# The opening of a graph-attention kernel reordered: weight chunks, first scores ahead of v, low parts on another engine

**Profile.** The page is one execution under the profiler, slowest core; times in us unless marked ns, Lnnn a source line. Parts: engine busy times, 40 slices in busy tenths (PEclk is TensorE's granted clock), DMA queues, the critical chain, the costliest instruction groups (busy, mean ns, idle before and its releaser), DMA issues.

```text
span 618.3 us, 15133 instructions
## 1 busy us (share of the span) xinstructions
PE 589.4 (95%) x4818; PEld 537.1 (87%) x4818; DVE 469.2 (76%) x1576; ACT 403.8 (65%) x1222; POOL 475.1 (77%) x423
## 2 busy tenths in 40 slices
PE   8799999999999999999999999999999999999555
PEld 7789999999898999989899998989999899999543
DVE  3476777787878788787878878887887977778753
ACT  5787666678666667866666786666678666667400
POOL 1898788878788887878888787888978788897521
PEclk9999999999999999999999999999999999999788
DMA  7045556665556566656556655655666565556543
GB/s 251 31 98 148 143 159 158 165 160 153 147 156 157 156 164 161 155 145 156 157 157 163 163 151 146 159 157 156 163 169 148 148 156 154 163 134 155 138 117 102
DMA packets 70295, 93.07 MB, mean 151 GB/s; under 512 B 10496, under 2 KB 66176, under 8 KB 70272
## 3 DMA queue, kind: packets, MB, share of 16 engines
q1 hardware_dynamic: 70272, 92.78, 57.2%
HBM read 29.82 MB, written 12.58 MB: 69 GB/s over the span
## 4 chain that ended last, share of the span: by engine, by line
PE 89%; POOL 4%; SPq 2%; DVE 2%; DMA 1%; issue 1%; ACT 0%; POOLq 0%
PE bank_s L231 63%; PE bank_c L295 15%; PE bank_s L277 11%; SPq L190 2%; DMA wv_raw<-wv_dram 1%; POOL qk_lo L616 1%; POOL probs L604 1%; DVE probs L473 1%; POOL xT_lo L587 1%; POOL wf_lo L593 0%; POOL wv_lo L593 0%; DMA probsT<-blocks 0%; DVE blocks L493 0%; SPq L174 0%; DVE ctx_lo L485 0%
## 5 line engine op out<-in xcount | busy, mean ns | idle before, releaser
L604 POOL TENSOR_TENSOR probs<-probs,inv 128x512 f32<-128x512 f32 x192 | 195.9, 1041 | 93.9 <-DVE inv L480 93.9
L378 ACT ACTIVATE probs<-probs,least 128x256 f32<-128x256 f32 x384 | 190.8, 499 | 14.5 <-DVE least L473 14.4
L473 DVE CUSTOM_DVE_ANT_0 probs<-bank_s,mask 128x256 f32<-128x256 f32 x384 | 140.3, 414 | 38.6 <-PE bank_s L277 38.6
L493 DVE STREAM_TRANSPOSE blocks<-probs 128x512 f32<-128x512 f32 x192 | 133.7, 701 | 36.4 <-POOL probs L604 36.4
L616 POOL TENSOR_TENSOR qk_lo<-qk,qk_hi 128x512 fp32r<-128x512 f32 x96 | 128.6, 1353 | 12.3 <-ACT qk_hi L401 12.2
L414 ACT COPY v<-bank_s 128x384 f32<-128x384 f32 x64 | 27.6, 482 | 154.8 <-PE bank_c L295 151.4
L295 PE MATMUL bank_c<-probsT,v 128*64 128x256 f32 x768 | 92.1, 390 | 5.0 <-DMA probsT<-blocks 5.0
L231 PE MATMUL bank_s<-xT_hi,wq_hi 128*128 128x256 f32 x288 | 84.0, 293 | 4.0 <-POOL xT_lo L587 1.5
L295 PEld LDWEIGHTS bank_c<-probsT,v 128*64 128x64 f32 x768 | 53.3, 139 | 37.4 <-issue 9.6
L231 PE MATMUL bank_s<-xT_hi,wk_hi 128*128 128x256 f32 x288 | 80.8, 281 | 0.0
L231 PE MATMUL bank_s<-xT_lo,wk_hi 128*128 128x256 f32 x288 | 80.7, 280 | 0.0
(11 more groups left out here) (57 smaller groups left out, 1425.7 us busy)
## 6 DMA issues: line engine op xcount, KB each, us to landing
probsT<-blocks SPq DMA_DIRECT2D x512, 96.0 KB, 2.1
xT_raw<-xT_dram SPq DMA_DIRECT2D x32, 384.0 KB, 3.2
resid<-x_dram SPq DMA_DIRECT2D x32, 384.0 KB, 4.6
out_dram<-y SPq DMA_DIRECT2D x32, 384.0 KB, 5.0
adj_in<-adj_dram SPq DMA_DIRECT2D x32, 64.0 KB, 2.8
wv_raw<-wv_dram SPq DMA_DIRECT2D x1, 576.0 KB, 6.8
wf_raw<-wf_dram SPq DMA_DIRECT2D x1, 576.0 KB, 7.8
wq_raw<-wq_dram SPq DMA_DIRECT2D x1, 384.0 KB, 5.3
```

Of the source, the lines that this page charges most:

```text
L378: e = act.activation(probs[:, h, j, :], probs[:, h, j, :], ACT.Exp, bias=least[:, h, j:j + 1], scale=-1.0, accum_out=total[:, h, j:j + 1])
L473: m = dve.tensor_tensor_reduce(probs[:, h, j, :], bank_s[h][:, j * T:(j + 1) * T], mask[par][:, j, :], -SCALE, LEAST_START, ALU.add, ALU.m ...
L493: t = dve.transpose(blocks[par][:, :, :, h].rearrange("p k r j b -> p j (k r) b"), probs[:, h].rearrange("p j (m a) -> p j m a", a=BLOCK))
L604: pool.tensor_tensor(probs[:, h], probs[:, h], inv[:, h, :].unsqueeze(2).to_broadcast((P, J, T)), ALU.mult).then_inc(probs_done[h], 1)
```

**Timings so far.**

| what | value |
|---|---|
| median of 3 runs | 619.98 us (619.88 to 621.79) |
| profiled execution: its time | 620.09 us |
| profiled execution: span | 618.3 us |
| TensorE matmul busy | 589.4 us (95%) |
| VectorE / ScalarE / GpSimd busy | 469.2 / 403.8 / 475.1 us (76 / 65 / 77%) |
| the chain that ended last | PE 89%, GpSimd 4%, DMA queue 2%, VectorE 2% |
| one exponential of 128x256 (ScalarE), and the read of its row sum | 499 ns, 188 ns |
| one division 128x512 and one low part of q and k 128x512 (GpSimd) | 1041 ns, 1353 ns |

**Reference program.**

```python
q = _heads(seq_inputs @ Wq + bq)
k = _heads(seq_inputs @ Wk + bk)
v = _heads(seq_inputs @ Wv + bv)
scores = jnp.einsum('bhqd,bhkd->bhqk', q, k) / np.sqrt(HEAD_SIZE)
bias = jnp.where(graph_mask, 0.0, NEG)[:, None]
probs = jax.nn.softmax(scores + bias, axis=-1)
ctx = jnp.einsum('bhqk,bhkd->bhqd', probs, v)
ctx = ctx.transpose(0, 2, 1, 3).reshape(seq_inputs.shape[0], seq_inputs.shape[1], H)
return ctx @ Wf + bf
...
x = _layernorm(x + _L0_gnn_ref(x, ..., adj), axis=-1)
```

**Modification.** The weights of q and k come in three chunks of 128 columns each, q and k in turn. TensorE projects q and k chunk by chunk, then does the scores of chunks 0 and 1 of batch 0, half of v, the scores of chunk 2 and the other half of v; the first v goes to the banks of the context. VectorE makes the first low parts of q and k, the high part of the v weight and the low part of the last weight; GpSimd keeps the low part of the v weight. ScalarE does the six heads' exponentials of batch 0 ahead of the outputs of q and k of batch 1, and the high part of the last weight behind them. The order of the first DMAs is changed, and 19 warming matmuls stand in place of 12.

```diff
-WARMING = 12
+WARMING = 19
...
-FIRST, OTHERS, ALL = slice(0, P), slice(P, H), slice(0, H)
-PARTS = [("q", FIRST), ("k", FIRST), ("q", OTHERS), ("k", OTHERS), ("v", ALL), ("f", ALL)]
+
+PARTS = [(kind, slice(c * P, (c + 1) * P)) for c in range(C) for kind in "qk"]
+PARTS += [("v", slice(0, H)), ("f", slice(0, H))]
+V_PART, F_PART = 2 * C, 2 * C + 1
...
@@ sync
             load_w(0)
             load_xT(0, 0)
             load_w(1)
-            sp.dma_start(bcol[:], bias_cols).then_inc(bcol_in, 16)
             load_w(2)
             load_w(3)
             load_w(4)
+            sp.dma_start(bcol[:], bias_cols).then_inc(bcol_in, 16)
+            load_w(5)
+            load_w(V_PART)
+            load_xT(1, 1)
             load_adj(0, 0)
             sp.dma_start(bf_rows[:], bf.to_broadcast((P, H))).then_inc(bf_in, 16)
-            load_xT(1, 1)
-            load_w(5)
+            load_w(F_PART)
...
@@ tensor: project_v
-                product3(bank_s[3 + j][:, 0:H],
+                to = bank_c[:, j * 512:j * 512 + H] if isinstance(n, int) and n == 0 else bank_s[3 + j][:, 0:H]
+                product3(to,
...
@@ tensor: scores
+                v_here = not isinstance(s, int) or s > 0
                 if c == 1:
                     wait(pe, qk_out_done[2], s + 1)
-                    wait(pe, v_done[0], s + 1)
+                    if v_here:
+                        wait(pe, v_done[0], s + 1)
...
@@ tensor: shift_product
-                pe.wait_ge(w_in[5], 16)
+                pe.wait_ge(w_in[F_PART], 16)
+
+                pe.wait_ge(v_done[1], 1)
...
@@ tensor: opening
-                pe.wait_ge(w_hi_done, 1)
-                project("q", 0, 0, gates=[(x_hi_done, 1), (qk_lo_done, 1), (x_lo_done, 1)])
-                pe.wait_ge(qk_lo_done, 2)
+                pe.wait_ge(qk_w_hi_done, 1)
+                project("q", 0, 0, gates=[(x_hi_done, 1), (qk_w_lo_done, 1), (x_lo_done, 1)])
+                pe.wait_ge(qk_w_lo_done, 2)
                 project("k", 0, 0).then_inc(qk_mm[0], 1)
-                pe.wait_ge(qk_lo_done, 3)
-                project("q", 1, 0)
-                pe.wait_ge(qk_lo_done, 4)
-                project("k", 1, 0).then_inc(qk_mm[1], 1)
-                project("q", 2, 0)
-                project("k", 2, 0).then_inc(qk_mm[2], 1)
-                project_v(0, 0, 0, gates=[(w_hi_done, 5), (x_lo_done, 1), (vf_lo_done, 1)])
+                for c in range(1, C):
+                    pe.wait_ge(qk_w_lo_done, 2 * c + 1)
+                    project("q", c, 0)
+                    pe.wait_ge(qk_w_lo_done, 2 * c + 2)
+                    project("k", c, 0).then_inc(qk_mm[c], 1)
+                scores(0, 0)
+                scores(0, 1)
+                project_v(0, 0, 0, gates=[(v_w_hi_done, 1), (x_lo_done, 1), (v_w_lo_done, 1)])
+                scores(0, 2)
                 project_v(0, 1, 0)
...
@@ scalar: opening
-                for i in range(5):
-                    high(i)
+                for i in range(2 * C):
+                    high(i, qk_w_hi_done)
                 act.wait_ge(bcol_in, 16)
                 for c in range(C):
                     qk_out(0, c)
                     qk_high(0, c)
-                high(5)
+                x_high(1, 1)
+
+                for h in range(4):
+                    exps(0, h)
+                copy_v(0, 0, 0)
+                exps(0, 4)
+                exps(0, 5)
+                copy_v(0, 1, 0)
+                for c in range(C):
+                    qk_out(1, c)
+                    qk_high(1, c)
+                    if c == 0:
+                        x_high(2, 0)
                 for j in range(J):
-                    copy_v(0, j, 0)
-                x_high(1, 1)
+                    copy_v(1, j, 1)
+                high(F_PART, f_w_hi_done)
 
             def slot(s, par, after):
+                if isinstance(s, int) and s == 0:
+                    return
...
@@ vector
+            def first_qk_low(c):
+                dve.wait_ge(qk_hi_done[c], 1)
+                dve.tensor_tensor(qk_lo[:, c], qk[:, c], qk_hi[:, c].bitcast(F32), ALU.subtract
+                                  ).then_inc(qk_done[c], 1)
...
@@ vector: opening
-                for i in range(1, 4):
-                    low(i)
-                make_mask(0, 0)
+                for i in range(1, 2 * C):
+                    low(i, qk_w_hi_done, i + 1, qk_w_lo_done)
+                dve.wait_ge(bcol_in, 16)
                 dve.tensor_copy(bv_rep[:], bcol[:, 2, :].unsqueeze(2).to_broadcast((P, C, P))
                                 ).then_inc(bv_rep_done, 1)
+                first_qk_low(0)
+                dve.wait_ge(w_in[V_PART], 16)
+                dve.tensor_copy(w_hi["v"][:], w_raw["v"][:]).then_inc(v_w_hi_done, 1)
+                first_qk_low(1)
+                make_mask(0, 0)
+                first_qk_low(2)
...
@@ vector: slot
                 if isinstance(s, int) and s == 0:
+                    low(F_PART, f_w_hi_done, 1, f_w_lo_done)
                     dve.wait_ge(shift_mm, 1)
+                    dve.wait_ge(bf_in, 16)
...
@@ gpsimd
-            for c in range(C):
-                if c == 2:
-                    low(4)
-                qk_low(0, c)
+            v_w_low()
             x_low(1, 1)
-            low(5)
             run(pool, slot)
```

More of the change, by code:

```diff
@@ L101, in build @@
         stored, moved = sems("stored", 2), sems("moved", 2)
-        w_hi_done, qk_lo_done, vf_lo_done = sem("w_hi_done"), sem("qk_lo_done"), sem("vf_lo_done")
+        qk_w_hi_done, qk_w_lo_done = sem("qk_w_hi_done"), sem("qk_w_lo_done")
+        v_w_hi_done, v_w_lo_done = sem("v_w_hi_done"), sem("v_w_lo_done")
+        f_w_hi_done, f_w_lo_done = sem("f_w_hi_done"), sem("f_w_lo_done")
         zeros_done, half_done = sem("zeros_done"), sem("half_done")
@@ L265, in scores @@
                     wait(pe, y_done[1], s - 2)
+                v_here = not isinstance(s, int) or s > 0
                 if c == 1:
                     wait(pe, qk_out_done[2], s + 1)
-                    wait(pe, v_done[0], s + 1)
+                    if v_here:
+                        wait(pe, v_done[0], s + 1)
                 if c == 2:
-                    wait(pe, v_done[1], s + 1)
+                    if v_here:
+                        wait(pe, v_done[1], s + 1)
                     wait(pe, y_done[0], s - 2)
@@ L331, in opening @@
                     pe.matmul(bank_s[0][:, 0:T], zeros[:, 0:P], zeros[:], start=True, stop=True)
-                pe.wait_ge(w_hi_done, 1)
-                project("q", 0, 0, gates=[(x_hi_done, 1), (qk_lo_done, 1), (x_lo_done, 1)])
-                pe.wait_ge(qk_lo_done, 2)
+                pe.wait_ge(qk_w_hi_done, 1)
+                project("q", 0, 0, gates=[(x_hi_done, 1), (qk_w_lo_done, 1), (x_lo_done, 1)])
+                pe.wait_ge(qk_w_lo_done, 2)
                 project("k", 0, 0).then_inc(qk_mm[0], 1)
-                pe.wait_ge(qk_lo_done, 3)
-                project("q", 1, 0)
-                pe.wait_ge(qk_lo_done, 4)
-                project("k", 1, 0).then_inc(qk_mm[1], 1)
-                project("q", 2, 0)
-                project("k", 2, 0).then_inc(qk_mm[2], 1)
-                project_v(0, 0, 0, gates=[(w_hi_done, 5), (x_lo_done, 1), (vf_lo_done, 1)])
+                for c in range(1, C):
[7 more added lines that the diff above has]
+                scores(0, 2)
                 project_v(0, 1, 0)
             def slot(s, par, after):
-                if has(s):
+                if has(s) and (not isinstance(s, int) or s > 0):
                     for c in range(C):
@@ L357, in slot @@
                     if isinstance(s, int) and s == 2:
-                        pe.wait_ge(vf_lo_done, 2)
+                        pe.wait_ge(f_w_lo_done, 1)
                     for j in range(J):
@@ L369, in _, with high @@
         def _(act):
-            def high(i):
+            def high(i, done):
                 kind, cols = PARTS[i]
                 act.wait_ge(w_in[i], 16)
-                act.copy(w_hi[kind][:, :, cols], w_raw[kind][:, :, cols]).then_inc(w_hi_done, 1)
+                act.copy(w_hi[kind][:, :, cols], w_raw[kind][:, :, cols]).then_inc(done, 1)
             def exps(s, h):
@@ L413, in copy_v @@
                 wait(act, c_mm[1], n - 1)
-                act.copy(v[par][:, j, :], bank_s[3 + j][:, 0:H]).then_inc(v_done[j], 1)
+                there = bank_c[:, j * 512:j * 512 + H] if isinstance(n, int) and n == 0 else bank_s[3 + j][:, 0:H]
+                act.copy(v[par][:, j, :], there).then_inc(v_done[j], 1)
             def opening():
-                for i in range(5):
-                    high(i)
+                for i in range(2 * C):
+                    high(i, qk_w_hi_done)
                 act.wait_ge(bcol_in, 16)
@@ L458, in _, with low @@
         def _(dve):
-            def low(i):
+            def low(i, hi_done, hi_parts, lo_done):
                 kind, cols = PARTS[i]
-                dve.wait_ge(w_hi_done, i + 1)
```

(13 more changed lines are left out.)

**Estimate beforehand.** TensorE was taken to set the pace, so only its start on batch 2's projections counted: GpSimd's list ends at 36.1, start 36.2 instead of 38.59, 2.4 us earlier, perhaps slightly more. Forecast 617.4 us, 8 in 10 between 614.8 and 619.6.

**After the run.** The edit hardly moved the run time (-0.45%).

The changed kernel took 618.11 us (median of 20 runs, 616.16 to 619.46) against 621.22 us for the kernel before on the same chip (619.08 to 622.52): ratio 0.9955, 95% interval 0.9944 to 0.9967, so 2.8 us less (2.1 to 3.5). The profiled execution took 617.35 us, its span is 615.5 us (before 618.3).

A forecast was written before the change was run, and what follows sets the result against it.

The forecast's parts named there:

- TensorE sets the pace of the steady part, and a lead gained in the opening is kept: Steady part: TensorE busy 299.48 of 300 us; its work from the start of batch 2's projections is unchanged, keeping the lead.
- The forecast start, 36.2 us: Opening: TensorE starts the projections of batch 2 at 36.2 us instead of 38.59, 2.4 us earlier, perhaps a little more.
- The low part of the last weight, 2.63 us, taken from GpSimd: Opening: this work, 2.63 us in the chain of waits to batch 2's projections, leaves that chain by going to VectorE.
- First scores masked, and the exponentials begun, at 16.4 us: Opening: weight casts end near 10.5 us, VectorE's low part near 15.6, first mask at 16.4; before, it started at 22.00.
- Exponentials at 8.2 us for six heads: ScalarE's opening: six heads at twice 499 and 188 ns each take 8.2 us; two copies of v then end at 25.6.
- GpSimd's two later low parts at 2.6 us: GpSimd's opening list: two low parts at 2.6 us, after three divisions (3.1), before the input's low part (1.81), ending at 36.1.
- ScalarE's six heads in a row give back part of the lead: Opening: batch 1's q and k outputs stand behind six heads, before three; gives back much, at worst all (620.5 us).
- The warning's other half: VectorE's opening: the last weight's casts between transposes and second masks help hold up batch 1, eating the lead: 620.5 us.

**Why the prediction was right, and where its sum was wrong.**

The changed kernel is 2.8 us faster (ratio 0.9955, 0.9944 to 0.9967), because TensorE reaches the point from which it is never short of work earlier. The projections of batch 2 start at 36.77 us instead of 38.59, 1.8 us; the steady part keeps this lead and adds 0.5, and the last batches, whose length differs by up to 2 us between the executions, 0.5. What moved that point is the order of the opening: the input of batch 1 is split and the exponentials are done ahead of v, so that the projections of batch 1 start at 20.64 us instead of 24.25, and GpSimd's list ends at 36.64 instead of 38.46. With ScalarE's old order alone put back the gain was gone (ratio 1.0011, 0.999 to 1.0031). In that run's trace TensorE waited 3.28 us, its clock fell, and batch 2 started at 38.44; without the fall TensorE's own list would have ended at 36.95, an estimate from the 14.07 us that it takes at the full clock. So ScalarE's new order is needed for the gain, but that it does more than spare TensorE this wait is not shown. With that one split moved ahead of v in the kernel before, and TensorE's wait for v filled with matmuls on zeros, batch 2 started at 36.53 instead of 38.28, of which 1.3 us are the moved split's and the rest an earlier v weight; the times of these two (618.66 and 618.99) are too close to show it.

Point by point:

- **TensorE sets the pace of the steady part, and a lead gained in the opening is kept.** Right in the main: the start moved by 1.8 us, and the context of the 30th batch starts 2.3 us earlier. The forecast start, 36.2 us, missed by 0.6. That the total came out so well is luck: the forecast was 2.6 us less (617.4 from 619.98), 2.4 of it from the start, and the measured 2.8 hold 1.8 from the start and 1.0 from the steady part and the last batches, where the forecast said that nothing changes.
- **The low part of the last weight, 2.63 us, taken from GpSimd.** Wrong as a cause of the earlier start. The step that failed was to read the chain of waits as the only path. A second one ended 0.3 us behind it: TensorE's own list from the projections of batch 1 to those of batch 2, 14.07 us, begun at 24.25, ends at 38.3. Moved alone to VectorE in the kernel before, the piece gave a ratio of 0.9985 (0.9969 to 1.0), and GpSimd was gone from the chain. Put back on GpSimd in the changed kernel, where GpSimd waits anyway, it left the ratio at 0.996 (0.9945 to 0.9976), and batch 2 started at 35.42, earlier still.
- **First scores masked, and the exponentials begun, at 16.4 us.** Wrong: the exponentials began at 18.73, though the last cast of the q and k weights ended at 9.45, where 10.5 was said. VectorE made the mask in 2.89 us and its third low part in 2.30 us, because GpSimd's splits ran beside them: the mask ended 0.29 us after the first of these (15.79 and 15.50), the low part 0.54 us after the second (18.01 and 17.47). With GpSimd's split of the v weight held back they took 0.42 and 0.69; the time did not follow (618.84 us), as TensorE then waited 1.87 us for that split and batch 2 started at 37.81. The Trainium skill's page "SBUF — State Buffer", section "Who interferes with whom", says that a VectorE instruction with two inputs in SBUF, or in a mode that uses two ports, and a GpSimd instruction that reads SBUF exclude each other for the whole instruction, and that the order of issue decides who waits. The trace agrees, in both directions: GpSimd's two low parts took 3.63 us instead of 2.52 while VectorE split the last weight (32.23 to 33.70).
- **Exponentials at 8.2 us for six heads.** Wrong: the prediction added the 188 ns that read the row sum to the 499 of each exponential, but the next one starts while the sum is read. They follow each other every 0.49 us, 12 in 5.9 us. This error was about as large as that of the masks and of the opposite sign, so that ScalarE came to the outputs of batch 1 at 25.4 us, where 25.6 was said. This part of the sum came out by two errors that cancelled, which is luck.
- **GpSimd's two later low parts at 2.6 us.** Wrong by 1.0: they took 3.6, beside VectorE's split of the last weight. This is more than the 0.6 by which the start was missed; GpSimd came to its list 0.25 us earlier than said.
- **ScalarE's six heads in a row give back part of the lead.** Supported by the times: GpSimd waits 2.8 us for ScalarE's high part at 26.95. With that output behind four heads, and the last weight split on GpSimd, the ratio was 0.9909 (0.9886 to 0.9932) against 0.996 with six. The trace of that run, taken from its slowest execution (620.23 us), does not show the mechanism; there batch 2 started only at 38.42. The warning's other half, that the last weight's split stands between the transposes and the second masks, showed when GpSimd's v split was held back: VectorE's split of the last weight took 2.37 us instead of 1.47, and the masks behind it were the last to release batch 2.
- **Left out: the steady part.** Before, VectorE's last step of the layer norm took 811 ns in the mean (100 to 540 us) and now 478, the longest 2.03 us: at 302.94 us one started 0.03 us after GpSimd's 1.84 us addition to the residual, and waited for it. Which engine came first was here a matter of hundredths of a microsecond. The slow step (811 to 818 ns) stands in the four traces in which GpSimd makes the low part of the last weight within the old opening, and there the way from the start of batch 2 to the context of the 30th batch took 532.1 to 532.9 us. In the seven others the step took 477 to 508 ns and that way 531.2 to 531.6 us; one of them is the kernel before with that one piece moved to VectorE. So the 0.5 us goes with this step; why the new opening leads into the better order stays open.
- **Left out: TensorE's clock.** In five of the runs with one part changed TensorE waited 1.9 to 3.3 us in the opening, and soon after the granted clock was 0.50 (1.2 GHz, where 1.00 is 2.4 GHz) for some 3 us; in the run with ScalarE's old order 72 matmuls took 11.28 us instead of 9.74. The page "TensorE: Matmul & The Clock Gate" of the Trainium skill, Part 1, says that a clock gate halves the rate according to how busy the engine has been of late; these rows agree. The two profiled executions of the comparison show no such fall in the opening, so their 1.8 us there hold none of it; in the last batches both have the clock down (0.52 and 0.59 in the mean from 580 to 585 us). But the kernel before has the long wait (2.96 us), the changed one a wait of 1.46, and with the long wait filled with matmuls on zeros the kernel before alone came to 0.9963 (0.9948 to 0.9977). Its trace shows that gain only behind the 30th batch, where one DMA issue took 0.60 us instead of 1.40. How much of the median's gain is the clock's stays open; with both kernels filled 1.2 us was left between the medians (618.99 and 617.79). Executions with the same mean granted clock point to a part that is not the clock's: at 0.985 and 0.986 six of the changed kernel took 616.16 to 617.94 us, and fifteen of the kernel before, not all on one chip, 619.30 to 620.63. At 0.988 there are two of each, and they overlap (616.55 and 617.39, and 616.74 and 617.13).
- **Not taken apart: the rest of the reordering.** No run takes back the weight chunks, TensorE's order or the seven more warming matmuls alone. In the changed kernel the matmuls of the first q and k follow each other every 0.12 us from 7.38 us on, in the kernel before every 0.21 us up to 9.07; what this is worth no run shows.

**What to carry to other kernels.**

In an opening, follow not only the chain that ended last but also the bottleneck engine's own list back from the point where it is never idle again: here the second path lay 0.3 us behind the first, and relieving the first alone gave no clear gain (ratio 0.9985, 0.9969 to 1.0). Before work is moved between VectorE and GpSimd, see what the other does at that moment: an instruction of 0.42 us became one of 2.89. A wait of the bottleneck engine can cost more than its length: behind one of 3.28 us 72 matmuls took 11.28 us instead of 9.74. Matmuls on zeros in such a wait are a cheap trial. And before a small step between two runs is put down to the line that differs, see whether it was there ahead of that line: the low part of the v weight came up to 0.7 us apart in kernels with the same loads in the opening.

**What the runs showed of the hardware that was not expected.**

- VectorE and GpSimd exclude each other even in the steady part. The mask made from the adjacency bytes takes 0.42 us alone and 867 ns in the mean from 100 to 540 us, where it starts beside a division of GpSimd and ends about 0.3 us after that one (in the kernel before, mask 292.34 to 293.21, division 291.88 to 292.92 us).
- A wait of TensorE of about 3 us is followed by the half clock in some executions and not in others: after 3.06, 3.17 and 3.28 us in three runs, not after 2.96 us in the profiled kernel before; also after waits of 1.87 and 2.27 us in two more, and not after 1.46 us in the changed kernel.
- One of the last 16 DMA issues took 1.1 to 1.8 us in eight kernels and 0.60, like the others, in the three with matmuls on zeros in a wait. In two of these three another issue, 6 to 7 us ahead of the first of the 16, took 1.78 and 1.34 us instead of 0.59. The cause stays open.
